# Experts stage: another place in VectorE's program for three subtractions per unit

## What was changed

In each unit VectorE's program has the same operations before and after; three of them, which make the low parts of the next unit's weights, take other places. Before, the order is `split_sums`, u2, `split_first`, u4, `split_last`, c22. After, it is u2, `split_sums`, u4, `split_first`, `split_last`, c22. Sizes, waits and the other engines' programs stay as they are.

```diff
                             ends = last and q == QUARTERS - 1 and m == W_UNIT
                             next_q = q if m == V_UNIT else (q + 1) % QUARTERS
-                            if not ends:
-                                split_sums(unit + 1, 1 - m)
                             if q == 0 and m == V_UNIT:
                                 wait_count(eng, h_hi_ready, 2 * ET * e)
                             into = {part: raised[part == "c12"][:] if m == W_UNIT else h_part(q, part) for part in ("c22", "c12", "c21")}
                             eng.wait_ge(p1_ready, unit + 1)
                             combine(unit, m, "u2", u2, 1, p1, "p6", None)
                             if not ends:
-                                split_first(unit + 1, next_q, 1 - m)
+                                split_sums(unit + 1, 1 - m)
                             combine(unit, m, "u4", into["c22"], 2, u2, "p5", "u2")
                             if not ends:
+                                split_first(unit + 1, next_q, 1 - m)
                                 split_last(unit + 1, next_q, 1 - m)
                             combine(unit, m, "c22", into["c22"], 3, into["c22"], "p7", "u4")
```

## What the kernel has to compute

```python
x = x + tanh(g_xattn) * xattn(layernorm(x), ctx, ...)      # first stage, 64 x 512 tokens of 512
xn = layernorm(x)
# router: top 2 of 8 experts per token; each expert takes its first CAPACITY = 1024 tokens
for e in range(8):
    xin = xn[tok]                      # 1024 x 512
    a = xin @ W[e]                     # 512 x 1024
    b = xin @ V[e]                     # 512 x 1024
    y = a * (b * sigmoid(b)) @ W_out[e]
    out = out.at[tok].add(y * w)
x = x + tanh(g_ffn) * out
```

## The kernel as it stood

| what | before |
|---|---|
| timed runs | 2064.21 us (2063.07 to 2065.48) |
| profiled execution, its own time | 2064.81 us |
| its span in the trace | 2063.0 us |
| granted TensorE clock, mean | 0.991 |
| TensorE (PE) busy | 1991.7 us, 97% |
| VectorE (DVE) busy | 1567.5 us, 76% |
| ScalarE (ACT) busy | 954.0 us, 46% |
| GpSimd (POOL) busy | 979.1 us, 47% |

### Profiler output for the unedited kernel

One profiled execution on the slowest core, in us unless ns is written; L12 is line 12 of the kernel. 1 busy time (PEld: TensorE's weight loads), 2 busy tenths in 40 slices (PEclk: granted clock), 3 DMA queues, 4 the chain that ended last, 5 costly groups with the idle time before them and its releaser, 6 DMA issues. The chain is left out here.

```text
span 2063.0 us, 31312 instructions
## 1 busy us (share of the span) xinstructions
PE 1991.7 (97%) x9703; PEld 1633.7 (79%) x9703; DVE 1567.5 (76%) x3224; ACT 954.0 (46%) x1609; POOL 979.1 (47%) x903
## 2 busy tenths in 40 slices
PE   5999999999999999999779999999999999999998
PEld 3888888788888888888668878788888887888776
DVE  7788888788888888888678587776777767677673
ACT  3556565555555555555344334343443434343341
POOL 2145455555555555555364453545535345353532
PEclk9999999999999999999989999999999999999999
DMA  5456653688888888888632323223222332232311
GB/s 150 146 181 232 218 177 109 195 270 271 275 268 265 268 268 276 269 269 278 213 81 82 125 85 108 97 81 127 99 94 86 102 112 97 97 113 77 107 45 67
DMA packets 177200, 334.17 MB, mean 162 GB/s; under 512 B 26480, under 2 KB 61300, under 8 KB 177079
## 3 DMA queue, kind: packets, MB, share of 16 engines
q1 hardware_dynamic: 140428, 231.03, 34.8%
q0 software_dynamic: 33600, 99.92, 14.8%
q10 hardware_dynamic: 3051, 1.73, 0.3%
HBM read 224.20 MB, written 119.05 MB: 166 GB/s over the span
## 5 line engine op out<-in xcount | busy, mean ns | idle before, releaser
L593 PE MATMUL ps_o<-w_hi,xt_hi 128*128 128x512 f32 x1024 | 422.5, 413 | 0.0
L595 PE MATMUL ps_o<-w_hi,xt_lo 128*128 128x512 f32 x1024 | 402.9, 393 | 0.0
L594 PE MATMUL ps_o<-w_lo,xt_hi 128*128 128x512 f32 x1024 | 400.1, 391 | 0.0
L1424 PE MATMUL bank<-t_hi,a_hi 128*128 128x512 f32 x896 | 355.4, 397 | 23.9 <-DVE t_lo L1675 11.7
L1425 PE MATMUL bank<-t_lo,a_hi 128*128 128x512 f32 x896 | 350.4, 391 | 0.0
L1426 PE MATMUL bank<-t_hi,a_lo 128*128 128x512 f32 x896 | 350.2, 391 | 0.0
L731 ACT ACTIVATE xt_hi<-ps_t 128x512 fp32r<-128x512 f32 x256 | 151.9, 593 | 358.2 <-PE ps_t L567 358.2
L894 DVE SCALAR_TENSOR_TENSOR x<-ps_o,gate,x_in 128x512 f32<-128x512 f32 x256 | 191.8, 749 | 116.8 <-PE ps_o L595 87.7
L526 POOL DMA_INDIRECT rows<-pool_dram,plug_rows x188 | 205.0, 1090 | 56.2 <-issue 51.2
L1424 PEld LDWEIGHTS bank<-t_hi,a_hi 128*128 128x128 f32 x896 | 168.9, 188 | 76.4 <-DVE raised L1633 21.3
L595 PEld LDWEIGHTS ps_o<-w_hi,xt_lo 128*128 128x128 f32 x1024 | 192.1, 188 | 43.5
(11 more groups left out here) (171 smaller groups left out, 3690.7 us busy)
## 6 DMA issues: line engine op xcount, KB each, us to landing
x_in<-in_x SPq DMA_DIRECT2D x64, 1024.0 KB
out_x<-x SPq DMA_DIRECT2D x63, 1024.0 KB, 5.2
c_in<-in_ctx SPq DMA_DIRECT2D x64, 308.0 KB
o_raw<-in_W_out SPq DMA_DIRECT2D x64, 256.0 KB, 3.0
tok<-tokens_dram SPq DMA_DIRECT2D x56, 256.0 KB, 2.8
weights<-in_W SPq DMA_DIRECT2D x16, 512.0 KB, 3.5
weights<-in_V SPq DMA_DIRECT2D x16, 512.0 KB, 4.6
wv_raw<-in_W SPq DMA_DIRECT2D x16, 512.0 KB, 3.6
```

What stands on the lines that cost most here:

```text
L593: eng.matmul(ps_o[j][:], xt_hi[j][:, own], w_hi[:, c, :], start=c == 0, stop=False)
L594: eng.matmul(ps_o[j][:], xt_hi[j][:, own], w_lo[:, c, :], start=False, stop=False)
L595: mm = eng.matmul(ps_o[j][:], xt_lo[j][:, own], w_hi[:, c, :], start=False, stop=last and c == KC - 1)
L1424: eng.matmul(out, s_hi, m_hi, start=first, stop=False, skip_group_check=True)
```

## Measured

New time over old: 1.0026, so close to no change.

The change makes the kernel slower: 2069.32 us median (2068.14 to 2071.84, eleven runs) against 2064.4 us (2062.01 to 2066.23, eleven runs of the kernel before), a ratio of 1.0026, 95% interval 1.0017 to 1.0035. That is about 5 us more.

What follows compares the result with a forecast made beforehand. TensorE was taken to run without a break but for short stalls, mostly p3 waiting for u4 in W units. 7.9 us gained there, less 2.4 in V units and 0.8 at experts' ends, about 5 net: 2059.2 us, range 2055.0 to 2064.0.

Steps and rivals of the forecast that it cites:

- the gain in W units: Start of p3, waiting for u4: u4 ends 0.33 us earlier in 24 W units, 7.9 us gained.
- The end of the expert: Last W unit of an expert: two low parts ahead of c22 cost 0.1 us, 0.8 us at eight ends.
- worst case for this place: Last unit of each expert: postponed low parts and slower operations beside GpSimd delay the second product by 0.6 us.
- V units: u4 in V units ends just when p3 is due: about 0.1 us lost in each of 24, 2.4 us.
- these three terms: 7.9 us gained in W units, 2.4 us given back in V units, 0.8 us at the ends of experts.
- The strongest way to the other side: Second product 0.6 us later per expert, V units stalling 0.3 us: 4.8 and 7.2 outweigh 7.9, 2068 us; slower 0.06.

## Afterwards

### Why the prediction was wrong

**The main cause.** The prediction had 2059.2 us, 5 us faster; measured was 5 us slower. VectorE's order in a unit was sums' low parts, u2, `split_first`, u4, `split_last`, c22 (u2, u4 and c22 are sums read out of TensorE's banks, the other three are low parts of the next unit's weights). The new order puts two of the low parts, `split_first` and `split_last`, between u4 and c22, where one stood before, and in the last W unit of an expert nothing takes up that delay: VectorE runs without a gap above 0.1 us through the sums c22 and c12, three weighings (products with the activated V part) and the low part of `h`, the input of the second product, and TensorE waits for that low part before it starts that product. The wait grew from 0.52 to 1.89 us per expert. Less the 0.26 us that the same unit gains at u4, that is 1.1 us, the same as the difference between a middle expert with the whole change (127.60 us) and one with the old order in its last W unit (126.50). With only the last W unit of each expert changed the kernel took 2073.09 us; with all but those changed it took 2061.93 us; with the whole change and only these two low parts moved behind those of `h` it took 2061.91 us, where the kernel before takes about 2064.

**What bounds the kernel, and the gain in W units: right, a little too large.** It was read that in each W unit (the product with W) TensorE's fifth product, p3, waits for u4, and that the change brings u4 forward by 0.33 us. It came 0.26 us sooner (the stall 0.68 to 0.42 us) in most, 0.33 in the first of an expert (0.75 to 0.42). Those waits fell from 18.5 to 11.0 us in seven experts. For 24 W units that makes some 6.8 us instead of the 7.9 forecast.

**The end of the expert: the step that failed.** The prediction named the chain from c22 over the weighings and the low part of `h` to the second product, and saw that the two low parts now stand ahead of it, but put it at 0.1 us worse than before at each end, without a working. Measured from the start of p3 the second product begins 1.36 us later (5.54 to 6.90), less 0.26 us that p3 comes sooner: 1.1 us worse, seven times (the last expert has no next weights), or 7.7 us, where 0.8 in all was counted. Even its worst case for this place (0.6 us) was too small. Two things were overlooked. The first: from u4 to c22 the delay is the whole of `split_first`, 0.91 us, and in the chain before there was next to no idle time to take it up (VectorE's operations followed one another at most 0.1 us apart). The second: `split_last` went from 0.41 to 0.95 us. A sum of GpSimd ran beside it before too, but began just behind it (1500.41 against 1500.38), while now `split_last` starts in the middle of one (1504.84, the sum from 1504.32 to 1505.51). It is as slow in almost every unit, as the operation's duration shows (minimum/median/maximum in ns), before and then after:

```profile
L1626 DVE TENSOR_TENSOR a_lo<-weights,a_hi x27: 406/409/996, 1178.2 to 1977.0; 128x256 fp32r<-128x256 f32 x27
```

```profile
L1626 DVE TENSOR_TENSOR a_lo<-weights,a_hi x27: 954/955/961, 1180.7 to 1985.3; 128x256 fp32r<-128x256 f32 x27
```

0.91 and 0.54 us, less their overlap, are the 1.37 us between u4 and c22. How much the slower `split_last` alone costs was not tried by itself; it is read from the trace. It doesn't hang on GpSimd's sums being late: with only `split_first` moved behind u4 they began early, and `split_last` took 0.95 us as well.

**V units: right for two of three, far too small for one.** The prediction said that the V units (the product with V; an expert has four quarters, each with a V and a W unit) would begin to stall by a little, as u4 there comes just when p3 is due, 0.1 us each, 2.4 us in all. In the third and fourth quarter the weight load waits 0.25 to 0.30 us; TensorE loses the 0.1 us that was meant (0.33 us from p3's first matmul to the next, where 0.23 is usual). In the second quarter of the middle experts the weight load waits 0.84 to 0.90 us where there was 0.27 or nothing. The first W unit of an expert, whose weighings already run beside GpSimd (1.20 and 1.76 us for an operation that takes 0.69 alone), passes on the same postponed work, and VectorE comes to the next u2 late. From the start of p3 in that W unit to that in the next V unit it was 9.66 us and is 10.29, 0.6 us for each expert. Added up over TensorE's gaps in a middle expert, the V units lose some 0.8 us, which by eight experts is an estimate of 6.4 us instead of 2.4. This is the second term that was mis-sized: with the whole change but for the last W unit, a middle expert took 126.50 us, where it takes 126.47 without any change, so the gain in W units was used up.

**What the prediction didn't have.** With these three terms the kernel would be over 7 us slower; 4.9 were measured. In the traces the first expert got 0.8 us shorter and the last one 2.3. The last had stalls of 1.49 and 0.90 us in its V units before the change, and they fell to 0.34 us each. Why these two experts differ was not tried.

**The strongest way to the other side** was a later second product together with longer stalls in V units, for 2068 us. That is near the 2069.3 measured and names the right places, but its sizes were 0.6 us for each end, where 1.1 was measured, and 0.3 us for each V unit. Any slower time had been given six chances in a hundred, far too few for a chain already known to have no gap.

### What to carry to other kernels

An operation put behind the one that an engine is waiting for doesn't leave the critical path by that alone: it moves to the next sum in the same in-order program. Follow it to the end of the iteration, above all where a stage ends and the next product waits for that engine's last result; in this kernel no slack took it up there, and a special order for this one place kept the rest of the gain (2061.9 us instead of 2069.3). Here the half of the change that takes one operation off the path to u4, without putting a longer one into it, was worth more than both halves: with only `split_first` moved the kernel took 2057.46 us, with the wait at the second product still at 1.7 us.

### What the runs showed of the hardware that was not expected

A VectorE operation with both inputs in SBUF gets longer beside GpSimd's additions, and which of the two starts first decides by how much. The 128x256 subtraction takes 0.41 us alone. Before the change it began just ahead of a sum of GpSimd in 44 of 64 units and took 0.41 or 0.42 us in all of them, while that sum got longer (0.98 us at 1500.41, where the same sum has 0.72 alone); 17 began in the middle of a sum and took 0.81 to 1.01 us. After it, 61 of 64 begin in the middle of a sum and take 0.95 or 0.96 us. The 128x512 subtraction takes 0.68 us alone and 0.91 beside the sums, the 128x512 weighing 0.69 and up to 1.83. Sums with one input in PSUM take 0.68 in the same places (c22 at 1505.71, beside GpSimd's sum at 1505.47). The Trainium skill, page "SBUF — State Buffer", section "Who interferes with whom", says that a VectorE instruction with two SBUF inputs contends with a GpSimd instruction that reads SBUF, because its second input comes through the read interface that they share. The trace agrees, with 0.41 against 0.95 us and the unchanged 0.68 us of the sums with only one such input.

The stages before the experts, whose code is the same, ended 2.6 us apart in the two profiled executions (first expert's head at 1046.01 and 1048.60 us). Over the first 60 us the granted clock was 0.91 of full speed in one and 0.83 in the other; each is a mix of stretches at 2.4 and at 1.2 GHz (columns: window, length, then busy us and count of PE, PEld, DVE, ACT, POOL, and the clock, DMA share, GB/s; before, then after):

```profile
0.00:60.00 60.00, 35.92 (x179) 24.80 (x180) 45.48 (x151) 21.17 (x37) 12.81 (x13) 0.91 0.45 135
```

```profile
0.00:60.00 60.00, 37.93 (x171) 26.54 (x172) 43.96 (x147) 19.50 (x34) 12.83 (x13) 0.83 0.44 129
```

That the clock made the 2.6 us is not shown; the trace only has both. For a difference of 5 us, one pair of profiles is misleading in its spans, 6.2 us apart here; the period of the middle experts is not touched by it (1.08 us per expert, the clock at 1.00 there).
